# Reordering the opening of a layer-norm, recurrence and coupling-network kernel

## The diff under test

Four things change, all in the opening. The scratch stores move from GpSimd's queue to the sync engine's, in between its loads, so the sync engine waits for each group's transposed statistics where the store stands. x with tokens on the partitions and all weights are laid out by the host so that each partition's row is contiguous. The order of the lists of ScalarE, VectorE and TensorE changes: each `inverse` follows its `stats`; `scan(0)` comes ahead of `stats(3)`; four weighted sums instead of six stand ahead of tile 0's first layer; later roots stand behind tile 0's activations. Tile 0's attention is split: four blocks behind weighted sum 13, the other four between the steps of the global gate.

```diff
-                sync.dma_start(out=bl(ring[i % 5]),
-                               in_=xr_h[2 * i:2 * i + 2].rearrange("b p f -> p b f")).then_inc(s_rl[i % 5], 16)
+                sync.dma_start(out=ring[i % 5][:], in_=xr_h[i]).then_inc(s_rl[i % 5], 16)
...
+            def scr_store(g):
+                sync.wait_ge(s_mrT, g + 1)
+                if g >= 1:
+                    sync.wait_ge(s_scr, 64 * g)
+                dst = scr[g * 1024:(g + 1) * 1024].rearrange("(j i q) -> i j q", i=4, q=32)
+                for i in range(4):
+                    sync.dma_start(out=dst[i], in_=mrT[g % 2][32 * i:32 * i + 8, :]).then_inc(s_scr, 16)
...
             ring_load(2)
             ring_load(3)
+            ring_load(4)
             x_load(1)
+            scr_store(0)
+            ring_load(5)
+            mr_load(0)
+            ring_load(6)
+            scr_store(1)
+            mr_load(1)
+            ring_load(7)
             w_load(0)
-            ring_load(4)
+            ring_load(8)
+            scr_store(2)
             w_load(1)
-            mr_load(0)
-            ring_load(5)
-            mr_load(1)
-            ring_load(6)
-            ring_load(7)
+            ring_load(9)
+            ring_load(10)
+            scr_store(3)
+            ring_load(11)
             w_load(2)
-            ring_load(8)
+            ring_load(12)
+            scr_store(4)
             w_load(3)
-            for i in range(9, NT):
-                ring_load(i)
+            ring_load(13)
+            ring_load(14)
+            scr_store(5)
+            ring_load(15)
+            scr_store(6)
+            scr_store(7)
...
@@ gpsimd @@
-            for g in range(NGRP):
-                pool.wait_ge(s_mrT, g + 1)
-                if g >= 1:
-                    pool.wait_ge(s_scr, 64 * g)
-                for i in range(4):
-                    dst = scr[g * 1024:(g + 1) * 1024].rearrange("(j i q) -> i j q", i=4, q=32)
-                    pool.dma_start(out=dst[i], in_=mrT[g % 2][32 * i:32 * i + 8, :]).then_inc(s_scr, 16)
-                if g == 2:
-                    halo(0)
+            halo(0)
...
@@ scalar @@
+            act.wait_ge(s_set, 1)
             root(0)
             root(1)
-            root(2)
             cast_x(0)
-            root(3)
-            act.wait_ge(s_set, 1)
             for j in range(4):
                 gelu_u(0, j)
                 keep_uv(0, j)
+            root(2)
             cast_x(1)
-            root(4)
+            cast_scan(0)
+            root(3)
             gelu2(0, 0, 0)
             gelu2(0, 0, 1)
             gelu3(0, 0)
             tanh_k(0, 0)
-            cast_scan(0)
+            root(4)
             root(5)
+            root(6)
+            root(7)
             evict(0, 0)
             evict(0, 1)
...
@@ vector @@
             stats(0)
+            inverse(0)
             stats(1)
-            inverse(0)
-            stats(2)
+            normalise(0)
             inverse(1)
-            normalise(0)
...
-            stats(3)
+            stats(2)
             inverse(2)
             normalise(1)
+            scan(0)
+            stats(3)
+            inverse(3)
             scale_w(0)
+            stats(4)
+            inverse(4)
             scale_w(1)
-            stats(4)
-            inverse(3)
+            stats(5)
+            inverse(5)
             scale_w(2)
+            stats(6)
+            inverse(6)
             scale_w(3)
...
@@ tensor @@
-            for i in range(6):
+            for i in range(4):
                 z_sum(i)
...
-            z_sum(6)
-            z_sum(7)
+            for i in range(4, 8):
+                z_sum(i)
...
-            z_sum(8)
-            z_sum(9)
+            for i in range(8, 14):
+                z_sum(i)
             pe.wait_ge(s_wc, 4)
             pe.wait_ge(s_diag, 1)
             for e in range(4):
                 attention(0, e)
-            z_sum(10)
-            z_sum(11)
-            for e in range(4, 8):
-                attention(0, e)
-            for i in range(12, NT):
+            for i in range(14, NT):
                 z_sum(i)
```

More of the change, by code:

```diff
@@ L43, in build_nc @@
     xt = nc.dram_tensor("x_t", [NT, P, NCH * TT], F32, kind="ExternalInput").ap()
[L44 to L50, removed]
+    xr_h = nc.dram_tensor("x_n", [NT, P, 2 * D], F32, kind="ExternalInput").ap()
+    wts_h = nc.dram_tensor("w_ret_t", [4, P, 2 * D], F32, kind="ExternalInput").ap()
+    w1_h = nc.dram_tensor("cn_w1", [P, NCH, D], F32, kind="ExternalInput").ap()
+    w2_h = nc.dram_tensor("cn_w2", [P, NCH, 512], F32, kind="ExternalInput").ap()
+    w3_h = nc.dram_tensor("cn_w3", [P, 4, 256], F32, kind="ExternalInput").ap()
+    g1_h = nc.dram_tensor("gc_w1", [P, NCH, 512], F32, kind="ExternalInput").ap()
+    g2_h = nc.dram_tensor("gc_w2", [P, 4, 256], F32, kind="ExternalInput").ap()
     sv_h = nc.dram_tensor("svec", [P, SV], F32, kind="ExternalInput").ap()
@@ L276, in w_load @@
                     sync.wait_ge(s_wc, i - 1)
-                sync.dma_start(
-                    out=bl(sv_[i % 2]),
-                    in_=wts_h[2 * P * i:2 * P * (i + 1)].rearrange("(c p) m -> p c m", p=P)).then_inc(s_wst[i % 2], 16)
+                sync.dma_start(out=sv_[i % 2][:], in_=wts_h[i]).then_inc(s_wst[i % 2], 16)
             def mr_load(k):
@@ L327, in _ @@
         def _(pool):
[L328 to L332, removed]
+            pool.dma_start(out=w1b[:], in_=w1_h).then_inc(s_w1, 16)
+            pool.dma_start(out=w2b[:], in_=w2_h).then_inc(s_w2, 16)
+            pool.dma_start(out=w3b[:], in_=w3_h).then_inc(s_w3, 16)
+            pool.dma_start(out=gw1b, in_=g1_h).then_inc(s_g1, 16)
+            pool.dma_start(out=gw2b[:], in_=g2_h).then_inc(s_g2, 16)
             pool.wait_ge(s_small, 32)
@@ L474, in _ @@
             a.then_inc(s_ga, 1)
+            evict(0, 2)
             bank = filled("g2")
@@ L479, in _ @@
             a.then_inc(s_ga, 1)
+            evict(0, 3)
             bank = filled("g3")
@@ L709, in _ @@
                               op0=ALU.mult).then_inc(s_w1n, 1)
-            stats(3)
+            stats(2)
             inverse(2)
             normalise(1)
+            scan(0)
+            stats(3)
+            inverse(3)
             scale_w(0)
+            stats(4)
+            inverse(4)
             scale_w(1)
-            stats(4)
-            inverse(3)
+            stats(5)
+            inverse(5)
             scale_w(2)
+            stats(6)
+            inverse(6)
             scale_w(3)
[L719 to L723, removed]
             stats(7)
-            inverse(6)
             inverse(7)
@@ L878, in _ @@
             pe.matmul(out=bank[:, 8:9], lhsT=ones_f[:], rhs=rmsum[:], start=True, stop=True).then_inc(full, 1)
+            attention(0, 4)
+            attention(0, 5)
             bank, full = empty("g1")
@@ L886, in _ @@
             i.then_inc(full, 1)
+            attention(0, 6)
             bank, full = empty("g2")
@@ L894, in _ @@
             i.then_inc(full, 1)
+            attention(0, 7)
             bank, full = empty("g3")
@@ L954, with w_layout @@
     srow[0, 2] = np.asarray(inputs["L0_ffn_adaptive_range"], np.float32).reshape(())
+    def w_layout(w, nch):
+        w = np.asarray(w, np.float32)
+        return np.ascontiguousarray(w.reshape(nch, P, w.shape[1]).transpose(1, 0, 2))
     common = {
-        "w_ret_t": np.ascontiguousarray(W.T),
-        "cn_w1": np.ascontiguousarray(np.asarray(inputs["L0_ffn_cn_w1"], np.float32)),
-        "cn_w2": np.ascontiguousarray(np.asarray(inputs["L0_ffn_cn_w2"], np.float32)),
-        "cn_w3": np.ascontiguousarray(np.asarray(inputs["L0_ffn_cn_w3"], np.float32)),
-        "gc_w1": np.ascontiguousarray(np.asarray(inputs["L0_ffn_gc_w1"], np.float32)),
-        "gc_w2": np.ascontiguousarray(np.asarray(inputs["L0_ffn_gc_w2"], np.float32)),
+        "w_ret_t": np.ascontiguousarray(
+            W.T.reshape(4, 2, P, D).transpose(0, 2, 1, 3).reshape(4, P, 2 * D)),
+        "cn_w1": w_layout(inputs["L0_ffn_cn_w1"], NCH),
+        "cn_w2": w_layout(inputs["L0_ffn_cn_w2"], NCH),
+        "cn_w3": w_layout(inputs["L0_ffn_cn_w3"], 4),
+        "gc_w1": w_layout(inputs["L0_ffn_gc_w1"], NCH),
+        "gc_w2": w_layout(inputs["L0_ffn_gc_w2"], 4),
         "svec": svec,
@@ L970 @@
             x[b].T.reshape(NCH, P, NT, TT).transpose(2, 1, 0, 3).reshape(NT, P, NCH * TT))
-        m["x_n"] = np.ascontiguousarray(x[b].reshape(NB, P, D))
+        m["x_n"] = np.ascontiguousarray(
+            x[b].reshape(NT, 2, P, D).transpose(0, 2, 1, 3).reshape(NT, P, 2 * D))
         in_maps.append(m)
```

## The program it belongs to

```python
xn = layernorm(x)                                  # per token, over 1024 features
# recurrence along the tokens, then a 1024x1024 matmul, plus a 5-tap convolution per feature
s_t = a * s_{t-1} + (1 - a) * xn_t ;  y = s @ W.T + b + conv5(xn) + conv_b
# a global gate from the mean of xn over all tokens (1024 -> 512 -> 256 -> 1)
gf = sigmoid(net3(mean_t(xn)))
# three cycles of a coupling network on each token (1024 -> 1024 -> 512 -> 256 -> 1)
out = xn
for _ in range(3):
    tf = sigmoid(net4(out))
    coupling = 0.1 + adaptive_range * (0.7 * gf + 0.3 * tf - 0.5) * 2
    out = out + coupling * twist(out)              # twist: quarters swapped, some negated
result = x + y * silu(out)
```

## Where the time went without the edit

| what | value |
|---|---|
| time, median of 3 runs | 883.34 us (883.24 to 884.65) |
| the profiled execution's own time | 883.06 us |
| its span on the slowest core | 881.5 us (cores 871.6 to 881.5) |
| TensorE, VectorE, ScalarE, GpSimd busy | 82%, 78%, 57%, 7% of the span |
| mean granted TensorE clock on that core | 0.939 of full speed |
| DMA, first three of 40 slices (22 us each) | 8, 9, 9 tenths busy |

### Profiler output for the unedited kernel

One profiled execution on the slowest core, in us unless ns is written; L12 is line 12 of the kernel. 1 busy time (PEld: TensorE's weight loads), 2 busy tenths in 40 slices (PEclk: granted clock), 3 DMA queues, 4 the chain that ended last, 5 costly groups with the idle time before them and its releaser, 6 DMA issues.

```text
span 881.5 us, 16565 instructions; the slowest of 8 cores (871.6 to 881.5 us)
## 1 busy us (share of the span) xinstructions
PE 723.2 (82%) x5916; PEld 569.8 (65%) x5916; DVE 690.8 (78%) x948; ACT 500.3 (57%) x1047; POOL 62.1 (7%) x113
## 2 busy tenths in 40 slices
PE   0223589958999999999999999999999999999930
PEld 0000054326887878787878888888888787878820
DVE  3214546334699999999999999999999999999876
ACT  1000053124776767686868676776767676767540
POOL 6000110200001010101001010101010101010000
PEclk9965699967999999999999999999999999999965
DMA  8991375120031313131213223141313131220211
GB/s 201 260 183 62 110 236 192 49 108 1 1 109 49 109 49 109 49 109 49 109 55 103 90 67 110 47 148 48 119 48 109 48 109 49 109 97 1 97 48 48
DMA packets 20223, 81.35 MB, mean 92 GB/s; under 512 B 2736, under 2 KB 5808, under 8 KB 14000
## 3 DMA queue, kind: packets, MB, share of 16 engines
q1 hardware_dynamic: 14944, 75.55, 24.6%
q0 software_dynamic: 5200, 4.75, 3.9%
HBM read 68.20 MB, written 16.81 MB: 96 GB/s over the span
## 4 chain that ended last, share of the span: by engine, by line
DVE 35%; PE 27%; issue 17%; DMA 10%; ACT 8%; DVEq 1%; SPq 1%; POOL 0%; ACTq 0%; POOLq 0%
PE pb L807 8%; DVE scanb L586 8%; PE pb L837 5%; ACT h L410 5%; DVE Vs L655 4%; PE pb L772 4%; DVE xn L574 4%; DVE Gb L695 4%; DVE Gb L691 4%; DMA Gb<-x_n 4%; PE pb L840 3%; DMA scr_stats<-mrT 3%; DVE pre L654 2%; PE pb L817 2%; DMA xr<-x_n 2%
## 5 line engine op out<-in xcount | busy, mean ns | idle before, releaser
L807 PE MATMUL pb<-h,w2b 128*128 128x256 bf16 x1536 | 186.0, 277 | 28.5 <-ACT h L410 28.2
L807 PEld LDWEIGHTS pb<-h,w2b 128*128 128x128 bf16 x1536 | 148.9, 99 | 61.1 <-issue 42.4
L410 ACT ACTIVATE h<-pre,svec_s 128x256 bf16<-128x256 f32 x256 | 115.7, 518 | 119.6 <-DVE pre L634 75.9
L837 PE MATMUL pb<-svb,wtsb 128*128 128x256 bf16 x1024 | 132.7, 272 | 2.2 <-issue 1.1
L783 PE MATMUL pb<-xnb,w1b 128*128 128x256 bf16 x1024 | 124.6, 274 | 0.0
L837 PEld LDWEIGHTS pb<-svb,wtsb 128*128 128x128 bf16 x1024 | 98.9, 98 | 17.9 <-issue 6.5
L783 PEld LDWEIGHTS pb<-xnb,w1b 128*128 128x128 bf16 x1024 | 99.7, 98 | 15.3 <-issue 1.0
L417 ACT ACTIVATE h<-pb,svec_s 128x256 bf16<-128x256 f32 x192 | 78.7, 473 | 34.6 <-PE pb L807 34.4
L840 PE MATMUL pb<-xnb,diag 128*128 128x256 bf16 x640 | 91.0, 272 | 0.0
L795 PE MATMUL pb<-xnb,w1b 128*128 128x256 bf16 x512 | 87.3, 272 | 0.0
L586 DVE TENSOR_TENSOR_SCAN scanb<-a_s,carry,xn 128x256 f32<-128x256 f32 x128 | 83.9, 726 | 0.0
(11 more groups left out here) (100 smaller groups left out, 992.4 us busy)
## 6 DMA issues: line engine op xcount, KB each, us to landing
xn<-x_t SPq DMA_DIRECT2D x16, 1024.0 KB, 4.9
xr<-x_t SPq DMA_DIRECT2D x16, 1024.0 KB, 8.3
y_t<-xr SPq DMA_DIRECT2D x16, 1024.0 KB, 3.9
xr<-x_n SPq DMA_DIRECT2D x7, 1024.0 KB, 7.7
sret<-w_ret_t SPq DMA_DIRECT2D x4, 1024.0 KB, 26.5
MR<-scr_stats SPq DMA_DIRECT2D x16, 256.0 KB, 6.2
Zb<-x_n SPq DMA_DIRECT2D x3, 1024.0 KB, 10.7
Gb<-x_n SPq DMA_DIRECT2D x3, 1024.0 KB, 12.0
```

What stands on the lines that cost most here:

```text
L410: act.activation(out=h1[0][:, 2 * j + m, :], in_=pre[:, n % 4, m, :], func=AF.Gelu, bias=svec[:, SV_B1 + 2 * j + m:SV_B1 + 2 * j + m + 1]) ...
L807: i = pe.matmul(out=bank[:, m * TT:(m + 1) * TT], lhsT=w2b[:, cc, e * P:(e + 1) * P], rhs=h1[c == 0][:, cc, :], start=(cc == 0), stop=(cc ...
L837: pe.matmul(out=o, lhsT=wtsb[:, c, e * P:(e + 1) * P], rhs=svb[:, c, :], start=(c == 0), stop=False)
```

## Forecast, written ahead of the run

The prediction took a chain of waits for transfers, vector steps and TensorE to bound the first 193 us, the loop unchanged. Terms: 27 + 5.7 - 3 - 4 = 26 us saved, giving 857 us, range 847 to 868.

## On the chip

Faster: a run takes 1.2% less time than it did.

The changed kernel takes 872.22 us (872.0 to 872.57, 4 runs) against 883.29 us for the kernel before: ratio 0.9876, 95% interval 0.9858 to 0.9895. The gain is 11 us where 26 were forecast.

A forecast was written before the change was run, and what follows sets the result against it.

The forecast's parts named there:

- The step that failed: Opening loads: contiguous rows may add little, since the opening is not limited by loads after about 60 us; no term given.
- the normalisation of tile 0: Opening: tile 0 normalised near 56 us instead of 80.92, after the first store, ring load 5 and the broadcast.
- its largest term: Opening, TensorE: weighted sum 6 near 101 us instead of 128.35, 27 us earlier.
- The reasoning on the order of the sync queue: Opening, sync queue: first store behind 7 MB, whose seventh lands near 48 us; store, ring load 5 and broadcast follow.
- The reason given for the zero: Opening: loads do not limit it after about 60 us, so contiguous rows on loads may add little.
- The first store: Opening, GpSimd's queue: first scratch store, sharing the queue with casting weight loads, is the costliest single wait, 27.52 us.
- The first layer of tile 0: Opening, TensorE: tile 0's first network, behind four weighted sums instead of six, starts near 64 us, not 110.
- Four attention blocks leaving the stretch: TensorE, sum 8 to end of sum 15: four of eight attention blocks leave, saving 5.7 us.
- The gaps: Opening: the tighter chain of loads, statistics, roots and sums opens gaps; 4 us allowed as cost.
- The gate's chain: Between sum 15's end and the first loop operation: moved attention blocks return partly inside these 11 us, costing about 3.
- the small terms: Opening, beside the 27 us: 5.7 us saved by moved attention blocks, less 3 for their return and 4 for gaps.
- The other side: Opening, sync queue: stopping at seven stores delays ring loads some 4 us each, giving 886 us; chance of slower 0.03.

## Review

### Why the prediction was right in its direction and wrong in its size

**The main cause.** The change makes the kernel 11 us faster and not the 26 forecast because one of its parts works against the others: the contiguous rows of the weights on GpSimd's queue. With only these five loads put back to their old rows, the changed kernel took 858.93 us instead of 872.22: they cost 13.3 us (12.2 by the ratios to the kernel before, and 14.0 us at the loop's first operation in the profiles). They take the first transfers' bandwidth from x: from 12 to 36 us x moved 4.18 MB before, 2.75 MB in the changed kernel and 4.96 MB with the old weight rows, while the packet counts of the sync queue and of GpSimd's were equal in each case to within 1% (895 and 893, 381 and 379, 685 and 689). The first statistics, and with them the first scratch store, hang on the first two loads of x: the second of them was used at 17.06 us before, 32.17 in the changed kernel, 14.00 with the old weight rows.

**The step that failed.** The prediction said that contiguous rows "may add little, since the opening is not limited by them after about 60 us", and so gave them no term. It took the pace of x in the first 50 us (31 us for 5 MB) from the kernel before, as if the weights beside it had not changed. At that pace it put the normalisation of tile 0 at 56 us, and from there came its largest term, 27 us at the seventh weighted sum (sum 6), which measured 16.3. With every row old, and the new orders and stores kept, the normalisation stood at 55.53; in the changed kernel at 64.21. The reasoning on the order of the sync queue was right and its input was not.

The reason given for the zero does not hold either. In the kernel before, three waits for loads of x stand in the chain behind 60 us, 31.6 us together:

```profile
69.93 7.24 DMA xr<-x_n
86.19 8.70 DMA xr<-x_n
109.12 15.61 DMA xn<-x_n
```

In the changed kernel no load of x is in the chain between the normalisation at 64.21 us and the loop.

**The first store.** The prediction held it for the costliest single wait (27.52 us behind the weights in GpSimd's queue) and its move for the source of the gain. By the same chain it was the second: the wait for the fifth MB of x ahead of it is 31.12 us. The new orders let the first store follow the second load of x, whose wait is 14.40 us with all rows old and 29.64 us in the changed kernel. That the move of the stores is the source of the gain is true beside the old rows: with the orders changed and the rows old, moving the stores took the kernel from 877.4 to 862.68 us, 14.7 us. Beside the new rows it is worth nothing: with the stores put back on GpSimd's queue the changed kernel took 871.12 us, the same ratio of 0.9876; the store was through at 53.59 us there, since the weights clear that queue sooner, and at 58.21 on the sync queue. The parts do not add up: rows alone gave 877.63 us and orders alone 877.4 beside 882.23, each some 5 us. The stores moved beside the old orders were not run.

**The first layer of tile 0.** It was forecast for 64 us and started at 78.53. The late x explains 8.6 us (with all rows old it started at 69.91). The rest is mostly a wait that the prediction missed: the third and fourth weighted sum stand ahead of the layer, and they need group 1's reciprocal, which the new order puts behind the normalisation. Their x had been read by 54.2 us, and they began at 69.13. With that reciprocal ahead of the normalisation the first layer started 7.1 us sooner and the kernel took 867.48 us, 4.7 us less (3.1 by the ratios, 4.5 at the loop's first operation).

**The other terms.** The lead at weighted sum 6 was to be 27 us and was 128.35 - 112.09 = 16.3: the first layer came 14.5 us late, and the way from it to sum 6 took 33.6 us where 37 were allowed. That the lead shrinks there was foreseen: the roots of groups 2 and 3 stand behind tile 0's activations, and the scan ahead of group 3's statistics, and TensorE waits 2.64 and 9.61 us for them. Four attention blocks leaving the stretch from sum 8 to sum 15 were to save 5.7 us; it went from 39.5 to 36.2 us, 3.3 less, since the first sum after the wait took 6.22 us instead of 3.59, with the granted clock at 0.72 from 130 to 140 us, a mean of its two levels. The gaps were allowed 4 us; between sums 6 and 8 the way got 3.9 us longer (14.15 to 18.09), of which 2.5 us are idleness before sum 8, whose root now stands behind tile 0's last activation and a load of its function table (1.28 us), and 1.4 us the lower clock in sum 6, 5.04 us instead of 3.59 (granted clock 0.70 from 112 to 117 us). The gate's chain was to cost 3 us and cost 4.0 (10.92 to 14.88). Together 16.26 + 3.26 - 3.94 - 3.96 = 11.62 us, which is the lead at the loop (192.92 - 181.30), and the loop is as before. So the small terms, -1.3 us together in the forecast and -4.6 measured, account for 3 of the missing 14 us, and the term of 27 us for 11.

**A word on the near hit.** With the weights' rows old and the rest of the change in place the time of 858.93 us lies close to the forecast 857, and the first layer at 64.67 close to 64. That is luck, for errors cancel there: the normalisation comes at 50.52 instead of 56, and the wait for the missed reciprocal gives that back; then the lead at sum 6 is 30.1 us instead of 27, and the small terms give that back (the loop starts 25.6 us sooner than before).

**The other side.** The feared way to a slower kernel, that the sync queue stops at each store and so delays x, does not show: the sync engine waits 85.9 us in all for the transposed statistics, but with the stores taken off it the time stays the same (871.12 beside 872.22 us).

### What to carry to other kernels

When two queues are busy at the same time, making the packets of one larger can take bandwidth from the other, as here 2.75 MB of x instead of 4.96 in the same 24 us. Lay out contiguously what the critical path reads first, and try short rows where a transfer is only needed later; starting such a transfer later was not tried here, nor were the old weight rows and the earlier reciprocal tried together. When a change moves a transfer out of a crowded queue and also thins that queue, suspect that the two gains are one and the same. And when work is put ahead of a layer on one engine, look up in the other engines' lists where its inputs are now made.

### What the runs showed of the hardware

From 12 to 36 us, while both queues had work, the two queues got equal packet counts to within 1% in the three kernels shown here and to within 2% in all eight, though the mean weight packet was 2.0 KB as written in the kernel before and 6.6 KB in the changed one.

The Trainium skill, page "DMA: Bandwidth & Descriptors", section "Queues, rings and completion order", says that each DMA engine goes round robin between the queues that it has work for, a packet at a time. The counts above agree with it, if the packets that the profile counts are those that it means, which no run here shows.

The bytes read came out nearly the same whatever the rows. The profile counts the weights at two bytes per element, as written, and they are read at four (w1b, of a million elements, is listed with 2048 KB), so read bytes of the 24 us are 4.18 + 2 x 1.79 = 7.76 MB before, 2.75 + 2 x 2.50 = 7.75 after, and 4.96 + 2 x 1.41 = 7.78 with the old weight rows: an estimate of some 323 GB/s for the profiled core in each. Over all eight kernels the same sum gives 7.65 to 7.80 MB. In this stretch the longer rows did not raise the total; they only moved its shares, x having 54%, 35% and 64% of it in the three kernels.

A lower clock after a wait ate part of what the waits gave back: two weighted sums of the changed kernel took 9.4 us (69.13 to 78.53) after a wait of 21.74 us, and 6.9 us in an unbroken stretch (139.67 to 146.54). The granted clock was 0.50 from 67 to 69 us, the lower of its two levels, 1.2 GHz, and 1.00 from 140 to 160 us, the upper, 2.4 GHz.
